# Unit-end tasks of a relative-position MLP spread over steps, and feature stores moved to the second stage

## The chip, the cores and the metric

The kernel runs on one core of one Trainium2 chip. The metric is device time in microseconds (us), as the median of several executions. The engines are TensorE (PE; its weight loads are shown as PEld), VectorE (DVE), ScalarE (ACT), GpSimd (POOL) and SyncE (SP), which here only issues DMAs. Each engine runs its own instruction list in order; semaphores alone tie the lists together.

## The reference, cut to what matters

Two layers follow each other on an input of 2 x 512 x 32 x 32. The first is an attention with deformed key positions, the second a group-norm attention that the change does not touch. In the first layer each of 16 (batch, group) pairs has 64 keys, whose positions `vgrid` are predicted from the queries, and 1024 queries. The bias of every query and key pair comes from a small MLP on their distance:

```
pos  = grid_q[:, :, None, :] - grid_kv[:, None, :, :]        # 2 numbers for each query and key
bias = sign(pos) * log1p(abs(pos))
bias = relu(bias @ cpb_w1 + cpb_b1)                          # 2 -> 128
bias = relu(bias @ cpb_w2 + cpb_b2)                          # 128 -> 128
bias = bias @ cpb_w3 + cpb_b3                                # 128 -> 1
attn = softmax(q @ k + bias);  out = attn @ v
```

The keys and values are sampled bilinearly from the image at `vgrid`; a weight of a sample is a product of two hats, `min(|d|-1, 0)` in x times the same in y.

## The kernel before, in words

**Stages.** Each stage is a block of its own: all engines meet at its end before any goes on. The first stage normalizes, makes q, predicts the positions, makes the features `log_f * sign_f` (split into three bf16 parts in `ft`), the hat weights `wt` and the sampled keys and values. The second stage computes the bias MLP and the softmax of the 16 pairs ("units"). The stages after it (output projection, MLP of layer 0, then layer 1) are untouched.

**Hats of the first stage.** For eight rounds `i`, ACT makes two absolute distances (L347) into a ring of four buffers. DVE turns each into a hat with a `tensor_scalar` (L472), into `ring_v` and `ring_p`. The even one is multiplied with the x hat by DVE (L476), the odd one by POOL (L504). DVE also does one step of the feature split in each of the rounds 0 to 4 (L444 to L456). PE samples batch 0 (L288) after round 3 and batch 1 after round 7.

**Stores.** The split features go to DRAM (`feat_x`, `feat_y`, L218 and L221) and are read back as broadcast columns `col_x`, `col_y` (`load_columns`, L115 and L119, 24 DMAs for one unit). SP issues in this order: 9 stores of quarter 0, a wait until they landed, the columns of units 0 and 1, 18 stores of quarters 1 to 3, a wait until they landed, end of the stage.

**Second stage.** A unit has 32 steps, a step two keys (`jb`) by 1024 queries (two halves `ih`); there are 512 steps. In step s POOL adds columns to `xr` (L813), two steps ahead. PE does `first` (L594, four row groups at once, into `p1`), `second` (L606 to L608: three matmuls for each of four halves, into a ring of three PSUM banks) and `third` (L618, into `sim`). ACT does `hi` (L689, two of 1024 columns from `p1`) and the relus of jb 0 (L695). DVE does `lo` (L753, two, from `p1` and `h1h`) and the relus of jb 1 (L761). `first(s+3)` may not write `p1` before `lo(s+2)` has read it. PE's order in an iteration s is `second(s,0)`, `second(s,1)`, `first(s+2)`, `seed` (L628, in m = 1 only), `third(s-1)`, then the task of a unit's end if m says so (m is the step within the unit).

**Unit end.** The softmax of unit r-1 is worked off in the first steps of unit r: copy `sim` to `sims` (ACT L702) between the two `hi` of m = 1; transpose (`turn`, PE L638) at the end of m = 1; max and shift from PSUM (DVE L769, L771) ahead of the `lo` of m = 2; exp (ACT L707) behind the relus of m = 2; sum, reciprocal, product (DVE L776, L778, L782) between `lo` and relus of m = 3; transpose back (PE L647) at the end of m = 4; its copy (ACT L713) ahead of the `hi` of m = 5; the value products (PE L655), one at the end of m = 6 and one at the end of m = 8; their copies (ACT L719) ahead of the `hi` of m = 7 and m = 9. The transposes and value products take banks of the same ring of three, in the order of `uses_of_ring`; `wait_for_bank` waits until the use three places earlier has been read. The last unit's end has no step to hide in and runs as a chain.

Of the kernel before, what the change touches and what calls it, by code (L numbers as in the profile page):

```python
# [53 lines left out]
def deformable_then_attention(nc, x_d, small_d, const_d, qw_d, kw_d, vw_d, ow_d, w1_d, w2_d, qkw_d, vpw_d,  # L54
# [9 lines left out]
    with outer:  # L64
# [29 lines left out]
        with ExitStack() as l0:  # L94
# [3 lines left out]
            w1s = sb(l0, "w1s", [P, P], bf16)  # L98
            col_x = sb(l0, "col_x", [P, 2, STEPS, WW], bf16)
# [4 lines left out]
            COLS_IN = 4 * 2 * len(SPLIT_ROWS) * 16  # L104

# [17 lines left out]
            with ExitStack() as a:  # L123
# [8 lines left out]
                ft = sb(a, "ft", [P, 3, 8, 2, 32], bf16)  # L132
# [56 lines left out]
                stored_first = sem(a, "stored_first")  # L189
                stored_rest = sem(a, "stored_rest")  # L190
                w1_steps = sem(a, "w1_steps")
                distance_done = sem(a, "distance_done")
                hat_done = sem(a, "hat_done")
                weights_even = sem(a, "weights_even")
# [7 lines left out]
                def _(sp):  # L202
# [10 lines left out]
                    for nh in range(4):  # L213
                        landed = stored_first if nh == 0 else stored_rest
                        for k in range(3):
                            if nh == 0:
                                sp.wait_ge(split_ready, k + 1)
                            sp.dma_start(feat_x[k, nh::4, :, :].rearrange("c p i -> p c i"), ft[:, k, nh::4, 0, :]  # L218
                                         ).then_inc(landed, 16)
                            for ih in range(2):  # L220
                                sp.dma_start(feat_y[k, ih, nh::4, :, :].rearrange("c p i -> p c i"),  # L221
                                             ft[:, k, nh::4, 1, ih * HH // 2:(ih + 1) * HH // 2]).then_inc(landed, 16)
                        if nh == 0:
                            sp.wait_ge(stored_first, 9 * 16)
                            load_columns(sp, 0)
                            load_columns(sp, 1)
                    sp.wait_ge(stored_rest, 27 * 16)
# [82 lines left out]
                def _(act):  # L310
# [32 lines left out]
                    for k in range(8 * B):  # L343
                        b, t = k // 8, k % 8
                        if k >= 4:
                            act.wait_ge(hat_done, k - 2)
                        nc.scalar.activation(image(ring_y[k % 4], 0), image(th_y, b), ACT.Abs, bias=co("neg_iy", t, t + 1)  # L347
                                             ).then_inc(distance_done, 1)
                    for b in range(B):
# [10 lines left out]
                def _(dve):  # L360
# [106 lines left out]
                    for i in range(4 * B):  # L467
                        for k, ring in ((2 * i, ring_v), (2 * i + 1, ring_p)):
                            dve.wait_ge(distance_done, k + 2)
                            if i >= 2:  # L470
                                dve.wait_ge(weights_even if k % 2 == 0 else weights_odd, i - 1)
                            nc.vector.tensor_scalar(ring[i % 2], ring_y[k % 4], -1.0, 0.0, ALU.add, ALU.min  # L472
                                                    ).then_inc(hat_done, 1)
                        dve.wait_ge(hat_done, 2 * i + 2)
                        b, t = i // 4, 2 * (i % 4)
                        nc.vector.tensor_tensor(image(wt[:, t, :], b), image(ring_v[i % 2], 0), image(hx, b), ALU.mult  # L476
                                                ).then_inc(weights_even, 1)
                        split_features(i)
# [11 lines left out]
                def _(pool):  # L490
# [10 lines left out]
                    for i in range(4 * B):  # L501
                        b, t = i // 4, 2 * (i % 4) + 1
                        pool.wait_ge(hat_done, 2 * i + 3)
# [1004 lines left out]
```

## Time and profile before

| what | us |
|---|---|
| median of 3 runs | 3510.62 (3509.58 to 3511.28) |
| the profiled execution's own time | 3511.65 |
| its span, first to last instruction | 3509.9 |
| PE / PEld / DVE busy | 3356.8 / 2018.4 / 2520.2 |
| ACT / POOL busy | 2120.8 / 764.6 |
| first stage | 0 to about 117 |
| second stage | about 117 to 2472 |

A matmul's end is modelled in these profiles, and matmuls overlap: PE's busy time is not PE at its peak. The distance from one start to the next is the better measure. A timeline row gives start, duration, engine, line, operation, output and inputs; a number in brackets is the engine's idle time just before the row, and behind the arrow the engine, tile and line that ended it. PEclk is the clock that TensorE was granted, 1.00 for 2.4 GHz and 0.50 for 1.2 GHz.

### The profile page before, as it was taken

Reading aid. Unit: us, or ns where it says so; the run is one execution under the profiler, and the core shown is the slowest. Engines: PE = TensorE matmul, PEld = TensorE weight load, DVE = VectorE, ACT = ScalarE, POOL = GpSimd, SP = SyncE. Lnnn points to the kernel's source line nnn. Section 1 sums busy time; section 2 is a strip of 40 time slices with the busy share of each in tenths; the row PEclk is TensorE's granted clock in tenths of the full one; section 3 lists DMA queues with packets and bytes.
Section 4 is the critical chain, followed back from the end, with each engine's and each line's share of the span. In section 5 each row is a group of like instructions: output and inputs, shape, how many; then the busy total and the mean of one; then the engine's idle time right before and its main releaser. Section 6 shows DMA issues by size and latency. Waiting matters only on the chain. (4 is left out here: it accounts for less than half of the span.)

```text
span 3509.9 us, 51021 instructions
## 1 busy us (share of the span) xinstructions
PE 3356.8 (96%) x18742; PEld 2018.4 (58%) x18742; DVE 2520.2 (72%) x3101; ACT 2120.8 (60%) x2812; POOL 764.6 (22%) x699
## 2 busy tenths in 40 slices
PE   6799999999999999999999999999999999999999
PEld 3455555555555555555555555555488875774676
DVE  7587887878878788787887878778533344663664
ACT  4477777777777677676777777777222223551553
POOL 2222222222222222222222222222111101330232
PEclk8899999999999999999999999999999999999999
DMA  2000000000000000000000000000200001001010
GB/s 80 6 2 1 2 1 2 2 1 2 1 2 2 1 2 1 2 2 1 2 1 2 2 1 2 1 1 1 84 16 27 19 0 34 22 19 42 19 37 25
DMA packets 24948, 40.90 MB, mean 12 GB/s; under 512 B 12048, under 2 KB 16656, under 8 KB 23696
## 3 DMA queue, kind: packets, MB, share of 16 engines
q1 hardware_dynamic: 24720, 37.80, 3.7%
q8 instruction: 150, 2.46, 0.3%
q14 instruction: 78, 0.64, 0.1%
HBM read 20.62 MB, written 4.59 MB: 7 GB/s over the span
## 5 line engine op out<-in xcount | busy, mean ns | idle before, releaser
L753 DVE SCALAR_TENSOR_TENSOR h1l<-p,h1h 128x1024 fp32r<-128x1024 f32 x1024 | 1207.4, 1219 | 383.2 <-ACT h1h L689 383.2
L689 ACT ACTIVATE h1h<-p 128x1024 fp32r<-128x1024 f32 x1024 | 996.1, 1023 | 478.8 <-PE p L594 478.5
L813 POOL TENSOR_TENSOR xr<-col_x,col_y 128x512 bf16<-128x512 bf16 x512 | 540.3, 1055 | 1813.7 <-PE p L594 1787.5
L606 PE MATMUL ring<-h1h,w2h 128*128 128x512 f32 x2048 | 866.6, 423 | 45.7 <-ACT h L695 41.6
L608 PE MATMUL ring<-h1h,w2l 128*128 128x512 f32 x2048 | 802.2, 392 | 0.0
L607 PE MATMUL ring<-h1l,w2h 128*128 128x512 f32 x2048 | 801.4, 391 | 0.0
L761 DVE TENSOR_SCALAR h<-ring,small 128x512 f32<-128x512 f32 x1024 | 717.6, 743 | 4.6 <-PE ring L608 4.6
L695 ACT ACTIVATE h<-ring,small 128x512 f32<-128x512 f32 x1024 | 698.6, 689 | 27.2 <-PE ring L608 24.6
L606 PEld LDWEIGHTS ring<-h1h,w2h 128*128 128x128 f32 x2048 | 384.1, 188 | 541.7 <-issue 411.8
L618 PE MATMUL sim<-h,small 128*32 128x512 f32 x4096 | 545.5, 605 | 0.0
L608 PEld LDWEIGHTS ring<-h1h,w2l 128*128 128x128 f32 x2048 | 385.1, 188 | 88.7
L607 PEld LDWEIGHTS ring<-h1l,w2h 128*128 128x128 f32 x2048 | 386.1, 189 | 61.5
L1411 POOL TENSOR_SCALAR pr<-pr,rinv 128x1024 f32<-128x1024 f32 x128 | 143.9, 1124 | 525.9 <-DVE rinv L1363 525.9
L594 PE MATMUL p<-xr,w1s 32*128 32x512 bf16 x2048 | 202.5, 385 | 40.7 <-DVE h1l L753 21.2
L1381 DVE TENSOR_REDUCE rmax<-ps 128x1 f32<-128x1024 f32 x128 | 156.5, 1223 | 111.5 <-PE ps L1182 111.5
L974 ACT ACTIVATE gl<-pa,small 128x512 f32<-128x512 f32 x64 | 44.1, 689 | 242.7 <-PE pa L907 242.7
L594 PEld LDWEIGHTS p<-xr,w1s 32*128 32x128 bf16 x2048 | 53.5, 91 | 225.3 <-issue 207.3
L1295 ACT ACTIVATE pr<-ps,rmx 128x1024 f32<-128x1024 f32 x128 | 142.3, 1111 | 59.4 <-DVE rmx L1385 58.6
L1016 DVE TENSOR_TENSOR hdl<-gl,hdh 128x512 fp32r<-128x512 f32 x64 | 45.6, 712 | 169.4 <-ACT hdh L980 167.5
L618 PEld LDWEIGHTS sim<-h,small 128*32 128x32 f32 x4096 | 80.7, 108 | 126.3 <-issue 126.3
L1193 PE MATMUL pp_<-const,pr 128*128 128x128 f32 x1024 | 141.3, 282 | 4.3 <-DVE ao L1354 4.1
L1193 PEld LDWEIGHTS pp_<-const,pr 128*128 128x128 f32 x1024 | 111.3, 142 | 27.0 <-issue 26.0
(176 smaller groups left out, 2755.6 us busy)
## 6 DMA issues: line engine op xcount, KB each, us to landing
raw<-in_w SPq DMA_DIRECT2D x16, 512.0 KB, 4.5
xs<-in_x SPq DMA_DIRECT2D x4, 1024.0 KB, 9.0
qhl<-qlo SPq DMA_DIRECT2D x16, 256.0 KB, 4.0
khh<-khh SPq DMA_DIRECT2D x16, 256.0 KB, 4.5
kll<-kll SPq DMA_DIRECT2D x16, 256.0 KB, 5.1
out<-xs SPq DMA_DIRECT2D x16, 256.0 KB, 2.0
ao<-in_qkw SPq DMA_DIRECT2D x1, 2048.0 KB, 8.1
ow<-in_ow SPq DMA_DIRECT2D x1, 1024.0 KB, 14.2
```

The costliest lines, as they stand in the source:

```text
L594: mm = nc.tensor.matmul(p1[:, g // 2, (g % 2) * HALF:(g % 2 + 1) * HALF], w1s[32 * g:32 * g + 32, :], xr[32 * g:32 * g + 32, s % 2, :, :]. ...
L606: nc.tensor.matmul(o, w2h[:, :], h1h[:, u, cols], start=True, stop=False)
L607: nc.tensor.matmul(o, w2h[:, :], h1l[:, u, cols], start=False, stop=False)
L608: nc.tensor.matmul(o, w2l[:, :], h1h[:, u, cols], start=False, stop=True).then_inc(l2_done, 1)
L618: mm = nc.tensor.matmul(sim[row:row + 32, :], small[:, at:at + 32], h2[:, s % 2, jb, ih, :], start=False, stop=(m == STEPS - 1), skip_grou ...
L689: nc.scalar.activation(h1h[:, 2 * (s % 2) + jb, :], p1[:, jb, :], ACT.Relu).then_inc(hi_done, 1)
L695: nc.scalar.activation(h2[:, s % 2, 0, ih, :], bank("half", s, 0, ih), ACT.Relu, bias=sm("cpb_b2")).then_inc(relu_a, 1)
L753: nc.vector.scalar_tensor_tensor(out=h1l[:, u, :], in0=p1[:, jb, :], scalar=0.0, in1=h1h[:, u, :].bitcast(fp32), op0=ALU.max, op1=ALU.subt ...
L761: nc.vector.tensor_scalar(h2[:, s % 2, 1, ih, :], bank("half", s, 1, ih), sm("cpb_b2"), 0.0, ALU.add, ALU.max).then_inc(relu_b, 1)
L813: nc.gpsimd.tensor_tensor(xr[:, s % 2, :, :], col_x[:, r % 2, m, :][:, None, :].to_broadcast([P, HH // 2, WW]), col_y[:, r % 2, m, :][:, : ...
L1193: mm = nc.tensor.transpose(pp_[:, st // 4, (st % 4) * P:(st % 4 + 1) * P], pr[:, u % 4, st * P:(st + 1) * P], ident)
L1381: nc.vector.tensor_reduce(rmax[:, w], ps[:, u % 2, :], X, ALU.max, negate=True).then_inc(max_found, 1)
```

## The change

- Unit end: every task has a step of its own and stands behind the relus on ACT and DVE: copy of `sim` m = 1, transpose and a new copy of the logits from PSUM to SBUF (`copy_logits`, ACT) m = 2, max m = 3, shift m = 4, exp m = 5, sum m = 6, reciprocal and product m = 7, transpose back and its copy m = 9, values m = 10. Max and shift read the SBUF copy.
- PE issues the two transposes between `second(s,0)` and `second(s,1)`, and both value products in one go between `second(s,1)` and `first(s+2)`. One value copy stays on ACT, the other goes to DVE. The ring's order follows.
- First stage: the odd hat is made by ACT as relu(1 - |d|), and its product with the x hat is done by DVE with a factor of -1; POOL has no product left there.
- The 9 stores of quarter 0 and the columns of unit 0 stay in the first stage; the columns of unit 1, the 18 other stores and the wait for them go to the start of the second stage on SP. `ft` lives through both stages.

The diff, cut to its core (left margins shortened):

```diff
+stored_first = sem(l0, "stored_first")
+stored_rest = sem(l0, "stored_rest")
+def store_features(sp, nh, k, landed):
+    sp.dma_start(feat_x[k, nh::4, :, :].rearrange("c p i -> p c i"), ft[:, k, nh::4, 0, :]).then_inc(landed, 16)
+    for ih in range(2):
+        sp.dma_start(feat_y[k, ih, nh::4, :, :].rearrange("c p i -> p c i"),
+                     ft[:, k, nh::4, 1, ih * HH // 2:(ih + 1) * HH // 2]).then_inc(landed, 16)
...
-    stored_first = sem(a, "stored_first")
-    stored_rest = sem(a, "stored_rest")
...
+    up_done = sem(a, "up_done")
...
-        for nh in range(4):
-            landed = stored_first if nh == 0 else stored_rest
-            for k in range(3):
-                if nh == 0:
-                    sp.wait_ge(split_ready, k + 1)
-                sp.dma_start(feat_x[k, nh::4, :, :].rearrange("c p i -> p c i"), ft[:, k, nh::4, 0, :]
-                             ).then_inc(landed, 16)
-                for ih in range(2):
-                    sp.dma_start(feat_y[k, ih, nh::4, :, :].rearrange("c p i -> p c i"),
-                                 ft[:, k, nh::4, 1, ih * HH // 2:(ih + 1) * HH // 2]).then_inc(landed, 16)
-            if nh == 0:
-                sp.wait_ge(stored_first, 9 * 16)
-                load_columns(sp, 0)
-                load_columns(sp, 1)
-        sp.wait_ge(stored_rest, 27 * 16)
+        for k in range(3):
+            sp.wait_ge(split_ready, k + 1)
+            store_features(sp, 0, k, stored_first)
+        sp.wait_ge(stored_first, 9 * 16)
+        load_columns(sp, 0)
...
-            b, t = k // 8, k % 8
+            b, t, i = k // 8, k % 8, k // 2
             if k >= 4:
-                act.wait_ge(hat_done, k - 2)
+                act.wait_ge(*((hat_done, i) if k % 2 == 0 else (up_done, i - 1)))
...
+            if k % 2 == 1:
+                act.wait_ge(distance_done, k + 2)
+                if i >= 2:
+                    act.wait_ge(weights_odd, i - 1)
+                nc.scalar.activation(ring_p[i % 2], ring_y[k % 4], ACT.Relu, bias=1.0, scale=-1.0
+                                     ).then_inc(up_done, 1)
...
         for i in range(4 * B):
-            for k, ring in ((2 * i, ring_v), (2 * i + 1, ring_p)):
-                dve.wait_ge(distance_done, k + 2)
-                if i >= 2:
-                    dve.wait_ge(weights_even if k % 2 == 0 else weights_odd, i - 1)
-                nc.vector.tensor_scalar(ring[i % 2], ring_y[k % 4], -1.0, 0.0, ALU.add, ALU.min
-                                        ).then_inc(hat_done, 1)
-            dve.wait_ge(hat_done, 2 * i + 2)
...
+            dve.wait_ge(distance_done, 2 * i + 2)
+            if i >= 2:
+                dve.wait_ge(weights_even, i - 1)
+            nc.vector.tensor_scalar(ring_v[i % 2], ring_y[2 * i % 4], -1.0, 0.0, ALU.add, ALU.min
+                                    ).then_inc(hat_done, 1)
+            dve.wait_ge(hat_done, i + 2)
+            dve.wait_ge(up_done, i + 1)
+            nc.vector.scalar_tensor_tensor(out=image(wt[:, t + 1, :], b), in0=image(ring_p[i % 2], 0), scalar=-1.0,
+                                           in1=image(hx, b), op0=ALU.mult, op1=ALU.mult).then_inc(weights_odd, 1)
...
-        for i in range(4 * B):
-            b, t = i // 4, 2 * (i % 4) + 1
-            pool.wait_ge(hat_done, 2 * i + 3)
-            nc.gpsimd.tensor_tensor(image(wt[:, t, :], b), image(ring_p[i % 2], 0), image(hx, b), ALU.mult
-                                    ).then_inc(weights_odd, 1)
...
-    ao_done = sem(bctx, "ao_done")
+    ao_done_a = sem(bctx, "ao_done_a")
+    ao_done_b = sem(bctx, "ao_done_b")
...
-    TURN, TURN_BACK, VALUES = 1, 4, (6, 8)
+    COPY_SIM, TURN, MAX, SHIFT, EXP, SUM, NORM, TURN_BACK, VALUES = 1, 2, 3, 4, 5, 6, 7, 9, 10
...
-            order += [("half", s, jb, ih) for jb in range(2) for ih in range(2)]
+            order += [("half", s, 0, ih) for ih in range(2)]
             if r > 0:
-                order += {TURN: [("turn", r)], TURN_BACK: [("back", r)], VALUES[0]: [("value", r, 0)],
-                          VALUES[1]: [("value", r, 1)]}.get(m, [])
+                order += {TURN: [("turn", r)], TURN_BACK: [("back", r)]}.get(m, [])
+            order += [("half", s, 1, ih) for ih in range(2)]
+            if r > 0 and m == VALUES:
+                order += [("value", r, ih) for ih in range(2)]
...
     def _(sp):
+        load_columns(sp, 1)
+        for nh in range(1, 4):
+            for k in range(3):
+                store_features(sp, nh, k, stored_rest)
+        sp.wait_ge(stored_rest, 27 * 16)
...
-                pe.wait_ge(shifted, before[1])
+                pe.wait_ge(logits_copied, before[1])
...
-                pe.wait_ge(ao_done, 2 * before[1] - 1 + before[2])
+                pe.wait_ge(ao_done_b if before[2] else ao_done_a, before[1])
...
-        def values(r, ih):
-            if ih == 0:
-                pe.wait_ge(pt_copied, r)
-            wait_for_bank("value", r, ih)
+        def values(r):
+            pe.wait_ge(pt_copied, r)
+            wait_for_bank("value", r, 0)
+            wait_for_bank("value", r, 1)
...
-            nc.tensor.matmul(bank("value", r, ih)[pp * DH:(pp + 1) * DH, :],
-                             vall[ih * J:(ih + 1) * J, n, pp * DH:(pp + 1) * DH],
-                             pts[ih * J:(ih + 1) * J, :], start=True, stop=True).then_inc(pv_done, 1)
+            for ih in range(2):
+                nc.tensor.matmul(bank("value", r, ih)[pp * DH:(pp + 1) * DH, :],
+                                 vall[ih * J:(ih + 1) * J, n, pp * DH:(pp + 1) * DH],
+                                 pts[ih * J:(ih + 1) * J, :], start=True, stop=True).then_inc(pv_done, 1)
...
+            if r > 0 and m == TURN:
+                turn(r)
+            if r > 0 and m == TURN_BACK:
+                turn_back(r)
...
+            if r > 0 and m == VALUES:
+                values(r)
...
-            if r > 0:
-                if m == TURN:
-                    turn(r)
-                if m == TURN_BACK:
-                    turn_back(r)
-                if m in VALUES:
-                    values(r, VALUES.index(m))
...
-        values(UNITS, 0)
-        values(UNITS, 1)
+        values(UNITS)
...
+        def copy_logits(r):
+            act.wait_ge(turned, r)
+            if r >= 2:
+                act.wait_ge(shifted, r - 1)
+            nc.scalar.activation(logits[:, :, :].rearrange("p a j -> p (a j)"), bank("turn", r), ACT.Copy
+                                 ).then_inc(logits_copied, 1)
...
-        def copy_out(r, ih):
-            act.wait_ge(pv_done, 2 * r - 1 + ih)
+        def copy_out(r):
+            act.wait_ge(pv_done, 2 * r - 1)
...
-            nc.scalar.activation(ao[rr, n, ih * HALF:(ih + 1) * HALF], bank("value", r, ih)[rr, :], ACT.Copy
-                                 ).then_inc(ao_done, 1)
+            nc.scalar.activation(ao[rr, n, 0:HALF], bank("value", r, 0)[rr, :], ACT.Copy).then_inc(ao_done_a, 1)
...
-            if r > 0:
-                if m == TURN_BACK + 1:
-                    copy_pt(r)
-                if m - 1 in VALUES:
-                    copy_out(r, VALUES.index(m - 1))
...
-            if r > 0 and m == TURN:
-                copy_sim(r)
-            if s + 1 < ALL_STEPS:
...
-            if r > 0 and m == TURN + 1:
-                exp(r)
+            if r > 0:
+                if m == COPY_SIM:
+                    copy_sim(r)
+                if m == TURN:
+                    copy_logits(r)
+                if m == EXP:
+                    exp(r)
+                if m == TURN_BACK:
+                    copy_pt(r)
+                if m == VALUES:
+                    copy_out(r)
...
+        copy_logits(UNITS)
...
-        copy_out(UNITS, 0)
-        copy_out(UNITS, 1)
+        copy_out(UNITS)
...
+        def find_max(r):
+            dve.wait_ge(logits_copied, r)
+            if r >= 2:
+                dve.wait_ge(shifted, r - 1)
+            nc.vector.tensor_reduce(negm[:, :], logits[:, :, :], X, ALU.max, negate=True).then_inc(max_done, 1)
         def shift(r):
-            dve.wait_ge(turned, r)
+            dve.wait_ge(max_done, r)
...
-            logits = bank("turn", r).rearrange("p (a j) -> p a j", j=J)
-            nc.vector.tensor_reduce(negm[:, :], logits, X, ALU.max, negate=True).then_inc(max_done, 1)
-            dve.wait_ge(max_done, r)
-            nc.vector.tensor_tensor(prob[:, :, :], logits, negm[:, :, None].to_broadcast([P, 8, J]), ALU.add
-                                    ).then_inc(shifted, 1)
-        def norm(r):
+            nc.vector.tensor_tensor(prob[:, :, :], logits[:, :, :], negm[:, :, None].to_broadcast([P, 8, J]),
+                                    ALU.add).then_inc(shifted, 1)
+        def find_sum(r):
...
+        def norm(r):
...
+        def copy_out(r):
+            dve.wait_ge(pv_done, 2 * r)
+            n, pp = (r - 1) // 2, (r - 1) % 2
+            rr = slice(pp * DH, (pp + 1) * DH)
+            nc.vector.tensor_copy(ao[rr, n, HALF:T], bank("value", r, 1)[rr, :]).then_inc(ao_done_b, 1)
...
-            if r > 0 and m == TURN + 1:
-                shift(r)
...
-            if r > 0 and m == TURN + 2:
-                norm(r)
...
+            if r > 0:
+                if m == MAX:
+                    find_max(r)
+                if m == SHIFT:
+                    shift(r)
+                if m == SUM:
+                    find_sum(r)
+                if m == NORM:
+                    norm(r)
+                if m == VALUES:
+                    copy_out(r)
+        find_max(UNITS)
...
+        find_sum(UNITS)
...
+        copy_out(UNITS)
```

## Rows read from the trace of the kernel before

**Rows 1.** Line L769, one instruction for each unit end: duration, first and last start.

```profile
L769 DVE TENSOR_REDUCE negm<-ring x15: 691/692/692, 273.6 to 2326.0; 128x8 f32<-128x512 f32 x15
```

**Rows 2.** Timeline, a step without a task (261.71 to 265.98) and the next.

```profile
261.71 0.39 PE L594 MATMUL p<-xr,w1s 32*128 32x512 bf16 x4
262.15 1.95 ACT L689 ACTIVATE h1h<-p 128x1024 fp32r<-128x1024 f32 x2 [1.02 <-PE p L594]
262.20 1.04 POOL L813 TENSOR_TENSOR xr<-col_x,col_y 128x512 bf16<-128x512 bf16 x1 [3.23 <-PE p L594]
263.21 2.36 DVE L753 SCALAR_TENSOR_TENSOR h1l<-p,h1h 128x1024 fp32r<-128x1024 f32 x2 [0.60 <-ACT h1h L689]
264.03 1.38 ACT L695 ACTIVATE h<-ring,small 128x512 f32<-128x512 f32 x2
265.48 1.40 DVE L761 TENSOR_SCALAR h<-ring,small 128x512 f32<-128x512 f32 x2
265.98 0.39 PE L594 MATMUL p<-xr,w1s 32*128 32x512 bf16 x4
```

**Rows 3.** Timeline, m = 1 to m = 3: seed, transpose, shift ahead of the lo.

```profile
270.57 0.39 PE L594 MATMUL p<-xr,w1s 32*128 32x512 bf16 x4
272.90 0.66 PE L638 MATMUL ring<-const,sims 128*128 128x128 f32 x4
273.31 0.48 PE L606 MATMUL ring<-h1h,w2h 128*128 128x512 f32 x1
277.42 0.40 PE L594 MATMUL p<-xr,w1s 32*128 32x512 bf16 x4 [0.64 <-DVE h1l L753]
```

**Rows 4.** Timeline, a value product alone, its copy ahead of the hi.

```profile
296.93 0.39 PE L594 MATMUL p<-xr,w1s 32*128 32x512 bf16 x4
298.25 1.07 PE L655 MATMUL ring<-pts,vall 64*64 64x512 f32 x2
299.25 0.50 PE L606 MATMUL ring<-h1h,w2h 128*128 128x512 f32 x1
303.40 0.40 PE L594 MATMUL p<-xr,w1s 32*128 32x512 bf16 x4
```

**Rows 5.** Timeline, end of the last unit: both value products, their copies.

```profile
2469.36 1.97 PE L655 MATMUL ring<-pts,vall 64*64 64x512 f32 x4 [0.69 <-ACT pts L713]
2471.36 1.08 ACT L719 ACTIVATE ao<-ring 64x512 f32<-64x512 f32 x2 [2.05 <-PE ring L655]
```

**Rows 6.** Windows, the last unit's end: us, busy us by engine, PEclk, DMA share, GB/s.

```profile
2466.00:2472.50 6.50, 3.08 (x8) 1.00 (x8) 1.43 (x3) 1.67 (x3) 0.00 (x0) 0.56 0.00 0
```

**Rows 7.** Timeline, the tenth unit end's product beside POOL.

```profile
1600.85 1.04 POOL L813 TENSOR_TENSOR xr<-col_x,col_y 128x512 bf16<-128x512 bf16 x1 [3.23 <-PE p L594]
1601.00 1.44 DVE L782 TENSOR_TENSOR probn<-prob,prob_sum 128x512 f32<-128x512 f32 x1 [0.23 <-DVE prob_sum L778]
```

**Rows 8.** Timeline of the first hat round: DVE's hat and product, POOL's product.

```profile
69.26 0.43 DVE L472 TENSOR_SCALAR xn<-xn 128x512 f32<-128x512 f32 x1 [0.19 <-ACT xn L347]
70.21 0.68 DVE L476 TENSOR_TENSOR ao<-xn 128x512 f32<-128x512 f32 x1
70.38 1.64 POOL L504 TENSOR_TENSOR ao<-xn 128x512 f32<-128x512 f32 x1 [52.77 <-DVE xn L472]
70.82 1.76 DVE L444 TENSOR_TENSOR xn<-xn 128x512 f32<-128x512 f32 x1
```

**Rows 9.** Timeline of the first stage's end: distances, sampling, last store, next stage.

```profile
68.50 3.78 ACT L347 ACTIVATE xn<-xn,const 128x512 f32<-128x512 f32 x6 [2.84 <-DVE xn L463]
91.07 5.50 PE L288 MATMUL pt<-ao,xnt 128*64 128x64 f32 x128 [4.77 <-POOL ao L504]
100.38 0.60 ACT L356 ACTIVATE vall<-pq 128x512 f32<-128x512 f32 x1 [1.19 <-PE pq L304]
114.53 0.98 SPq L221 DMA_DIRECT2D feat_y<-ft  x2
117.12 3.09 POOL L813 TENSOR_TENSOR xr<-col_x,col_y 128x512 bf16<-128x512 bf16 x3 [26.20 <-POOLq L123]
```

More of the change, by code:

```diff
@@ L98, in deformable_then_attention @@
             w1s = sb(l0, "w1s", [P, P], bf16)
+            ft = sb(l0, "ft", [P, 3, 8, 2, 32], bf16)
             col_x = sb(l0, "col_x", [P, 2, STEPS, WW], bf16)
@@ L131, in deformable_then_attention @@
                 kv = sb(a, "kv", [P, NCH, 2, J])
-                ft = sb(a, "ft", [P, 3, 8, 2, 32], bf16)
                 key = sb(a, "key", [P, 8, 2])
@@ L515, in deformable_then_attention @@
                 sims = sb(bctx, "sims", [P, HALF])
+                logits = sb(bctx, "logits", [P, 8, J])
                 negm = sb(bctx, "negm", [P, 8])
@@ L536, in deformable_then_attention @@
                 turned = sem(bctx, "turned")
+                logits_copied = sem(bctx, "logits_copied")
                 max_done = sem(bctx, "max_done")
```

## The prediction

> **What bounds the kernel now.** I read the timeline of the second stage first, since it holds two thirds of the span. A step without a task shows a closed pattern [rows 2]: `first` starts at 261.71 and again at 265.98, so a step is 4.27 us. PE has no waits in it, so PE bounds it. All offsets below count from that `first`. ACT: both `hi` from 0.44, relus from 2.32 to 3.70, then idle 1.02 until the next `hi`. DVE: both `lo` from 1.50 to 3.86, relus from 3.77 to 5.17, then idle 0.60 until the next `lo` at 5.77. POOL holds `xr` from 0.49 to 1.53. Second, line L769, which runs once in each unit [rows 1]: (2326.0 - 273.6) / 14 = 146.6 us a unit. 32 clean steps are 136.6, so a unit's end costs 10.0, and that is what the change works on, 15 times; the last unit's end is a chain of its own.
>
> Third, the timeline of one unit's end. `first` at 270.57 to transpose at 272.90 is 2.33 [rows 3]; the same stretch without a seed is 296.93 to 298.25 = 1.32 [rows 4]; the seed is 1.0 of PE's work. The transpose takes 272.90 to 273.31, 0.4. A value product alone takes 298.25 to 299.25, 1.0. PE's own work in a unit's end is thus 1.0 + 2 x 0.4 + 2 x 1.0 = 3.8, and 6.2 are stalls. Their cause: the tasks stand ahead of `hi` or `lo`, where the loop `first`, `hi`, `lo`, next `first` has little to spare (`lo` ends at 3.86; `first` wants it by 4.27). The step with max and shift is 270.57 to 277.42 = 6.85, and PE waits 0.64 for the `lo` in it [rows 3]; the step with a value copy ahead of the `hi` is 296.93 to 303.40 = 6.47, 2.2 over a clean one of which 1.0 is the product [rows 4].
>
> Fourth, the end of the first stage [rows 9]: ACT's last copy ends at 100.98, SP's last store is issued until 115.51, and the second stage starts at 117.12. For 16.1 us every engine waits for SP's queue. Before that PE's sampling of batch 1 (91.07) waits for POOL's last hat product.
>
> **Part 1, ACT's tasks behind the relus.** Copy of `sim`, logits copy, exp and copy of the transposed back are instructions of 128x512 like a relu, 0.69 (1.38 for two [rows 2]). From 3.70 they end by 4.39, and the next `hi` comes at 4.71: nothing each. The seed needs the copy of `sim` at 4.27 + 0.32 = 4.59: 0.2 to spare. The logits copy is new work, hidden in that gap; if it were not, it would cost up to 0.69.
>
> **Part 2, DVE's tasks behind the relus.** They have 0.60, and `first` has 4.27 - 3.86 = 0.41 for a late `lo`. Behind the `lo` of the 277.42 step PE starts about 0.15 after DVE's end, so 0.26 is usable. Max and sum (0.69 [rows 1]) make the next `lo` 0.09 late: nothing. Reciprocal and product are about 0.9 with their gap, and shift 0.7, but these two meet POOL. In the tenth unit the product started at 1601.00, POOL's `xr` at 1600.85; the product took 1.44 and ended 0.55 after POOL did [rows 7]. Both its inputs are in SBUF. In the new place it always starts inside POOL's 0.49 to 1.53 (DVE's relus end at 5.17 - 4.27 = 0.90), and so does the shift, which now reads an SBUF copy in place of PSUM. Each then ends at 1.53 + 0.55 = 2.08 where the `lo` wants to start at 1.50: 0.58 late, 0.26 hidden, 0.3 on PE. Bounds: 0 if POOL yields, 0.9 if nothing absorbs it. Two of them: 0.6 a unit.
>
> The Trainium skill, SBUF — State Buffer, section Who interferes with whom, says a DVE instruction with two SBUF inputs contends with a GpSimd one that reads SBUF, the later one blocking whole, and that `tensor_reduce` never does on trn2. That speaks against this change for the shift, as the row does for the product. If the two reductions blocked as well, against the page, the sum would be 15 x 2 x 0.3 = 9 us worse; no row of before shows one starting inside POOL's time.
>
> **Part 3, PE.** Seed 1.0, as before. A transpose between the halves of `second` is 0.4 plus two changes of weights pattern: from `first` to the next fp32 matmul is 1.32 - 1.0 = 0.32 for a work of like size, so I take 0.1 for each as an estimate: 0.6 (0.4 to 0.9), twice: 1.2. The ring: behind the transpose, half (1,0) needs relu (0,0) read, at 3.0; it starts at 3.3 or later, so no wait. The next step's first half needs the logits copy, at 4.3; it starts at 6.0.
>
> Values in one go: the second product's bank was used by half (1,0), whose DVE relu ends at about 4.51, plus 0.1 for the semaphore: PE waits from 4.27 to 4.61, 0.34. Do the two run side by side? They use different row groups. At the last unit's end four records (two products) took 1.97 [rows 5] while the clock was 0.56 of full over that stretch [rows 6]; one product at the full clock takes 1.0. At half that is 2.0 for one, and both were done in 1.97. So together 1.0, and 1.3 with the wait; 2.3 if they came one after the other. Their copies (ACT about 0.6, DVE about 0.7) start when the products end at 5.6 + 0.1; ACT's is over at 6.3 while the next `hi` wanted 5.6 + 0.44 = 6.04, 0.2 late, which the 0.26 of the loop takes up.
>
> A unit's end after: 1.0 + 1.2 + 1.3 + 0.6 = 4.1, and 0.2 for small waits I don't see: 4.3, against 10.0. Saved 5.7 x 15 = 85.5 us. Bounds: 3.6 (no contention) to 5.5 (values partly serial, waits of the ring), 68 to 96 us.
>
> **Part 4, stores to the second stage.** 24 column loads and 18 stores leave SP's first-stage list. The end at 100.98 is then followed by the meeting alone. After the last store 1.6 us passed, of which landing is the most; I give the meeting 0.4 (0 to 1.6). Gain 15.7. The 24 loads of unit 0 must be there by then: they follow the last quarter-0 store, as before, and the 48 loads plus 18 stores took up to 115.5, so 24 alone are done well ahead. In the second stage SP's queue has only the 24 loads and 18 stores ahead of its first wait, for which it has unit 0's 137 us; unit 1's columns are wanted 137 us later too. POOL's first `xr` no longer waits. Without that cover, a late column load would stall once, a few us.
>
> **Part 5, hats.** POOL's product takes 1.64 and holds DVE up: the feature step behind it took 1.76 [rows 8] where the like product takes 0.68. A round took (91.07 - 70.38) / 8 = 2.6. After, ACT does three of 0.63 [rows 9] and waits once for its own result, 2.0 a round; DVE does a hat of 0.43, two products that follow each other at 0.61 (70.21 to 70.82) and, in five rounds, a feature step of 0.4 to 0.68 more: 2.1 to 2.3, else 1.7. The first product waits for ACT's relu, at about 70.7; five rounds of 2.25 and three of 2.0, less the overlap of the last, end near 86. Before, 91.07. Gain 5.0 (2 to 6), as sampling and what follows (9.9 us) keep their length.
>
> **Part 6, last unit.** The chain gets the logits copy, +0.7; the two value copies run side by side, -0.4 (1.08 for both now [rows 5]): +0.3.
>
> **Sum.** 85.5 + 15.7 + 5.0 - 0.3 = 105.9. The profiled execution took 3511.65 (span 3509.9 and 1.75 around it), so 3405.7; the median shown lies 1.0 lower, so 3405.
>
> **Rivals.**
> A, slower: the tasks don't fit behind the relus either, since the loop through `p1` has only 0.26 to spare. Every one of the ten task instructions then costs what a value copy costs now, 2.2 - 1.0 = 1.2: 12 + 3.5 of PE's work = 15.5 a unit, 5.5 x 15 = 83 worse, less 21 of the first stage: 3510 + 62 = 3572. It decides from 11.4 a unit (10.0 + 21/15), 0.8 a task. For it: the stalls of today. Against it: the idle 1.02 and 0.60 sit exactly there. 2%.
> B, POOL and DVE: all four DVE tasks block and end 0.9 late (1.44 + the rest), little absorbed: 4 x 0.9 - 0.6 = 3.0 more a unit, 45 less gain: 3450. For it: [rows 7]; against: only two have two SBUF inputs. 10%.
> C, the first stage's gain is absent: its end waits for something else (a table load of ACT for each relu among the distances, or column loads): -20: 3425. 8%.
> D, the values run one after the other: +15: 3420. Against it [rows 5]. 5%.
>
> **How the numbers follow.** The forecast (3390 to 3415) has 75%. The range that holds it 8 in 10, with the bounds of C and D, is 3390 to 3427. A change of 0.2% is 7 us, about what a measurement tells from none. A and what I do not see on its side make slower 0.03; between, 0.01; faster 0.96.
>
> **What would show it.** Right: L769 or its like at a pitch of 141; second stage start near 96.5; the shift at 1.2 to 1.5 us beside a running `xr`, max at 0.7; four value records in 1.1. Wrong: PE waits for ACT's relus or `lo` in the task steps over 0.5 us; a pitch over 143; ACT table loads among the hats; value records over 2 us.

## The result, and the profile after

The changed kernel takes 3396.38 us (median of 4 runs, 3393.55 to 3397.21), beside 3510.1 us for the kernel before: a ratio of 0.9675, 95% interval 0.9659 to 0.9692, 113.7 us less. The forecast was 3405 us, 106 less. A second measurement, with the last experiments, gave 3396.84 and a ratio of 0.9677.

First the line that runs once in each unit, now L783 (duration, first and last start):

```profile
L783 DVE TENSOR_REDUCE negm<-logits x15: 677/681/682, 258.4 to 2226.1; 128x8 f32<-128x512 f32 x15
```

Against [rows 1]: (2226.1 - 258.4) / 14 = 140.55 us a unit, before 146.6. A step without a task is 4.273 in both kernels, 32 of them 136.7, so a unit's end costs 3.8 and not 9.9. Over 15 units that is 91 us.

The timeline of the unit end's steps m = 3 to m = 7 in the changed kernel shows which of them cost anything (L603 is `first`; the step's length is the distance to the next `first`):

```profile
398.42 0.39 PE L603 MATMUL p<-xr,w1s 32*128 32x512 bf16 x4
398.92 1.04 POOL L849 TENSOR_TENSOR xr<-col_x,col_y 128x512 bf16<-128x512 bf16 x1 [3.24 <-PE p L603]
399.23 0.68 DVE L783 TENSOR_REDUCE negm<-logits 128x8 f32<-128x512 f32 x1
...
402.69 0.39 PE L603 MATMUL p<-xr,w1s 32*128 32x512 bf16 x4
403.19 1.04 POOL L849 TENSOR_TENSOR xr<-col_x,col_y 128x512 bf16<-128x512 bf16 x1 [3.23 <-PE p L603]
403.51 1.26 DVE L789 TENSOR_TENSOR prob<-logits,negm 128x512 f32<-128x512 f32 x1
...
407.19 0.40 PE L603 MATMUL p<-xr,w1s 32*128 32x512 bf16 x4 [0.15 <-DVE h1l L768]
...
415.74 0.39 PE L603 MATMUL p<-xr,w1s 32*128 32x512 bf16 x4
416.23 1.04 POOL L849 TENSOR_TENSOR xr<-col_x,col_y 128x512 bf16<-128x512 bf16 x1 [3.23 <-PE p L603]
...
416.79 1.03 DVE L802 TENSOR_TENSOR probn<-prob,prob_sum 128x512 f32<-128x512 f32 x1
...
420.23 0.40 PE L603 MATMUL p<-xr,w1s 32*128 32x512 bf16 x4 [0.16 <-DVE h1l L768]
```

The max starts 0.31 into POOL's `xr` and takes 0.68, undisturbed; its step is 398.42 to 402.69 = 4.27, free. The shift starts as deep inside `xr`, takes 1.26 and ends 0.54 after POOL does, as in [rows 7]; its step is 402.69 to 407.19 = 4.50. The product starts later in `xr`, takes 1.03, ends 0.55 after POOL, and its step is 4.49. Where [rows 3] had PE wait 0.64 for the `lo`, it waits 0.15 and 0.16.

The transpose and the value products in their new places:

```profile
251.33 0.60 PE L647 MATMUL ring<-const,sims 128*128 128x128 f32 x4
251.68 0.48 PE L615 MATMUL ring<-h1h,w2h 128*128 128x512 f32 x1
...
429.63 1.08 PE L665 MATMUL ring<-pts,vall 64*64 64x512 f32 x4 [0.32 <-DVE h L776]
430.64 0.40 PE L603 MATMUL p<-xr,w1s 32*128 32x512 bf16 x4
430.71 0.59 ACT L734 ACTIVATE ao<-ring 64x512 f32<-64x512 f32 x1 [2.04 <-PE ring L665]
430.75 0.69 DVE L810 COPY ao<-ring 64x512 f32<-64x512 f32 x1 [0.61 <-PE ring L665]
```

The four records of both value products take 1.08 together, `first` follows 1.01 after their start: two products take the time of one in [rows 4]. PE waits 0.32 for a relu of DVE before it can start them.

The end of the first stage:

```profile
86.17 3.95 PE L285 MATMUL pt<-ao,xnt 128*64 128x64 f32 x128 [2.27 <-DVE ao L481]
93.92 0.60 ACT L359 ACTIVATE vall<-pq 128x512 f32<-128x512 f32 x1 [1.19 <-PE pq L301]
...
94.82 3.09 POOL L849 TENSOR_TENSOR xr<-col_x,col_y 128x512 bf16<-128x512 bf16 x3 [77.12 <-POOLq L132]
```

Against [rows 9], sampling of batch 1 starts at 86.17 (91.07), the last copy ends at 94.52 (100.98), and the second stage starts 0.3 later at 94.82 (117.12). That is 22.3 us less.

### The profile page after: what moved, and what is told of

Read it like the earlier page. It is cut to its first block and busy times, and to the rows that moved or that the text cites. A ratio compares the mean times of both kernels' runs of the same rounds, so it can differ in the third digit from the quotient of the medians.

```text
span 3394.5 us, 51075 instructions
## 1 busy us (share of the span) xinstructions
PE 3316.9 (98%) x18742; PEld 2017.3 (59%) x18742; DVE 2537.3 (75%) x3117; ACT 2130.9 (63%) x2820; POOL 744.0 (22%) x691
## 3 DMA queue, kind: packets, MB, share of 16 engines
HBM read 20.62 MB, written 4.59 MB: 7 GB/s over the span
## 5 line engine op out<-in xcount | busy, mean ns | idle before, releaser
L849 POOL TENSOR_TENSOR xr<-col_x,col_y 128x512 bf16<-128x512 bf16 x512 | 533.3, 1042 | 1780.8 <-PE p L603 1703.6
L603 PE MATMUL p<-xr,w1s 32*128 32x512 bf16 x2048 | 202.1, 385 | 10.4 <-DVE h1l L768 8.3
L603 PEld LDWEIGHTS p<-xr,w1s 32*128 32x128 bf16 x2048 | 52.2, 91 | 199.2 <-issue 197.0
L1229 PE MATMUL pp_<-const,pr 128*128 128x128 f32 x1024 | 140.5, 280 | 4.3 <-DVE ao L1390 4.0
```

The lines of the kernel that those rows point to most:

```text
L603: mm = nc.tensor.matmul(p1[:, g // 2, (g % 2) * HALF:(g % 2 + 1) * HALF], w1s[32 * g:32 * g + 32, :], xr[32 * g:32 * g + 32, s % 2, :, :]. ...
L849: nc.gpsimd.tensor_tensor(xr[:, s % 2, :, :], col_x[:, r % 2, m, :][:, None, :].to_broadcast([P, HH // 2, WW]), col_y[:, r % 2, m, :][:, : ...
L1229: mm = nc.tensor.transpose(pp_[:, st // 4, (st % 4) * P:(st % 4 + 1) * P], pr[:, u % 4, st * P:(st + 1) * P], ident)
```

## The experiments

**The parts alone.** Three kernels take the change apart. The first moves the stores only:

```diff
-                    for nh in range(4):            # SP, first stage: all 27 stores, columns of units 0 and 1
+                    for k in range(3): ...         # 9 stores of quarter 0, then the columns of unit 0
+                    load_columns(sp, 1)            # SP, second stage
+                    (18 stores, wait for them)
```

> The kernel before with the stores alone changed: SP keeps the 9 stores of quarter 0 and unit 0's columns in the first stage; unit 1's columns, 18 stores and the wait for them stand at the start of the second stage. Theory: the first stage then ends with ACT's last copy (100.98 us in the trace of before) plus a meeting of about 0.3 us, so the second stage starts near 101.3 instead of 117.12: 15.8 us less, 3494. Rival: the stage's end waits for something else as well (landing of unit 0's columns): at most 5 us less, 3505.

Measured: 3493.36, ratio 0.9952 (0.9936 to 0.9969), 16.9 less. Its trace has the last copy and the next stage as expected, 101.24 to 101.52:

```profile
100.64 0.60 ACT L352 ACTIVATE vall<-pq 128x512 f32<-128x512 f32 x1 [1.19 <-PE pq L300]
...
101.52 3.09 POOL L813 TENSOR_TENSOR xr<-col_x,col_y 128x512 bf16<-128x512 bf16 x3 [10.34 <-POOLq L132]
```

The second stage starts 15.6 earlier than in the kernel before. SP's queue alone held the end of the stage; nothing else was behind it.

The second changes the hats only:

```diff
-                            nc.vector.tensor_scalar(ring[i % 2], ...)      # odd hat on DVE
-                        nc.gpsimd.tensor_tensor(image(wt[:, t, :], b), ...) # its product on POOL
+                            nc.scalar.activation(ring_p[i % 2], ring_y[k % 4], ACT.Relu, bias=1.0, scale=-1.0)
+                        nc.vector.scalar_tensor_tensor(out=image(wt[:, t + 1, :], b), ...)
```

> The kernel before with the hats alone changed (odd hat by ACT, its product by DVE, POOL has none). Theory: the compute of the first stage ends about 6 us earlier, but SP's queue still closes the stage, and it only moves with the feature split, whose last step comes 2.4 us earlier (first column load at 84.69 in the trace of after, 87.13 before): 2.4 us less, 3508. Rival: the whole gain of compute shows, 5 to 6 us less, 3504.

Measured: 3505.9, ratio 0.9988 (0.9978 to 0.9997), 4.4 less, with 1 to 8 inside the interval, so the time does not part 2.4 from 5 or 6. The trace does. It ran with a first part of the stage 2.2 us later than the one of before, so I count from the first hat of the rounds (L115 is the first column load):

```profile
71.44 0.43 DVE L479 TENSOR_SCALAR xn<-xn 128x512 f32<-128x512 f32 x1 [0.19 <-ACT xn L348]
86.54 0.32 SPq L115 DMA_DIRECT2D col_x<-feat_x  x1
116.50 3.09 POOL L818 TENSOR_TENSOR xr<-col_x,col_y 128x512 bf16<-128x512 bf16 x3 [98.71 <-POOLq L123]
```

From the first hat to the second stage are 45.1 us, where before had 117.12 - 69.26 = 47.9 [rows 8, 9]: 2.8 less, as SP's queue moved (first column load 15.1 after the first hat, before 17.9), though ACT's last copy was over at 96.63. With both parts it is 94.82 - 69.34 = 25.5, 22.4 less than before; with the stores alone it is 32.0, 15.9 less. By the traces the two parts of the first stage are thus not additive, 15.9 + 2.8 against 22.4: the hats' further gain shows only with SP's queue out of the way. The times of the runs (16.9 and 4.4) are too coarse to show that.

The third has the first stage of before and the unit ends of after.

> The first stage of before with the second stage of after (without the stores at its start): only the unit ends are changed. Theory: the parts add up: 15 units at 140.5 instead of 146.6 give 91, the last unit's chain 0.3 more in our favour: 3419. Rival: part of the 91 us came with the first stage (a warmer clock, less waiting for columns): over 3425.

Measured: 3417.82, ratio 0.9738 (0.9722 to 0.9754), 92.4 less. With the first stage's 22.3 that makes 114.7, against 113.7 for all. The parts add up. A unit is 140.5 as in the changed kernel, (2247.6 - 280.3) / 14. The expectation has the last unit's chain with the wrong sign: it is 0.3 longer, as the prediction had it, and not shorter.

**Why the unit end got cheap: PE's order alone.** The kernel before with nothing changed but the place of three calls in PE's list, and the order of the ring's banks that follows from it:

```diff
                         second(s, 0)
+                        if r > 0 and m == TURN_BACK:      # m = 4
+                            turn_back(r)
                         second(s, 1)
+                        if r > 0 and m in VALUES:         # m = 6 and 8, still one product each
+                            values(r, VALUES.index(m))
                         if s + 2 < ALL_STEPS:
                             first(s + 2)
...
-                            if m == TURN_BACK:
-                                turn_back(r)
-                            if m in VALUES:
-                                values(r, VALUES.index(m))
```

> The kernel before in which only PE's own order is changed: the transpose back stands between the halves of second in m = 4, and each value product (still one in m = 6, one in m = 8) between second and first(s+2); ACT's and DVE's lists are untouched, so copy_pt and copy_out still stand ahead of the hi of m = 5, 7, 9. Theory P (what stalls is ACT waiting for a late PE task, and ahead of the hi of m + 1 is the same place as behind the relus of m): the stalls of 1.4 at the transposed back copy and 1.2 at each value copy go: 3.8 a unit, 57 us less, 3453. Rival L (my prediction's wording: the tasks' place ahead of hi is what costs): nothing of the stall goes, at most 10 us less, over 3500.

Measured: 3446.56, ratio 0.9817 (0.9801 to 0.9833), 63.7 less. The unit is 142.26 us, (2267.7 - 276.0) / 14; the timeline shows the transposed back copy and a value product:

```profile
L772 DVE TENSOR_REDUCE negm<-ring x15: 691/691/692, 276.0 to 2267.7; 128x8 f32<-128x512 f32 x15
...
286.88 0.60 PE L650 MATMUL ring<-const,probn 128*128 128x128 f32 x4
...
287.67 0.59 ACT L716 ACTIVATE pts<-ring 128x512 f32<-128x512 f32 x1
...
293.21 0.39 PE L597 MATMUL p<-xr,w1s 32*128 32x512 bf16 x4
297.47 1.07 PE L658 MATMUL ring<-pts,vall 64*64 64x512 f32 x2
298.47 0.39 PE L597 MATMUL p<-xr,w1s 32*128 32x512 bf16 x4
```

ACT's list is the old one, `pts` still "ahead of the `hi` of m = 5". But that place is the same as "behind the relus of m = 4"; in a list there is nothing between them. What changed is when PE delivers: the transpose (from 286.88) is issued between the halves of `second`, so the copy has its data when its turn comes, and the step with a value product is 293.21 to 298.47 = 5.26, PE's own 1.0 over a clean one, where it was 6.47 [rows 4]. So 4.3 of the 6.0 us saved in a unit come with three calls of PE's list; I expected 3.8.

The place of a task is not worth nothing, though. The copy of `sim`, still between the two `hi` of m = 1, makes its step 4.59 in this run as in the kernel before, and 4.27 in the changed kernel, where it stands behind the relus: 0.3 of the 1.7 left. Another 1.1 lie in the step with seed, transpose, max and shift, 6.85 here and 5.76 in the changed kernel; there the change moves the transpose, the max and the shift at once, and no run parts them.

**The reverse.** The changed kernel with both transposes put back behind `third`:

```diff
-                        if r > 0 and m == TURN: turn(r)            # between second(s, 0) and second(s, 1)
-                        if r > 0 and m == TURN_BACK: turn_back(r)
                         ...
                             third(s - 1)
+                        if r > 0 and m == TURN: turn(r)
+                        if r > 0 and m == TURN_BACK: turn_back(r)
```

> The changed kernel in which PE issues both transposes at the end of the iteration (behind third, as before the change), with ACT's copies where the change has them, behind the relus of m = 2 and m = 9. Theory P (a copy that waits for a late PE task holds up the next hi): 1.3 us for each, as the transposed back copy cost before, 2 x 1.3 x 15 = 39 more: 3435. Rival L (behind the relus suffices): within 3 us of 3396.

Measured: 3441.34, ratio 0.9804 (0.9789 to 0.9819), 45 more than the changed kernel.

```profile
L785 DVE TENSOR_REDUCE negm<-logits x15: 674/675/676, 259.3 to 2269.1; 128x8 f32<-128x512 f32 x15
...
252.12 0.39 PE L605 MATMUL p<-xr,w1s 32*128 32x512 bf16 x4
...
254.13 0.60 ACT L719 ACTIVATE logits<-ring 128x512 f32<-128x512 f32 x1 [2.58 <-PE ring L649]
254.62 1.94 ACT L699 ACTIVATE h1h<-p 128x1024 fp32r<-128x1024 f32 x2
...
258.18 0.40 PE L605 MATMUL p<-xr,w1s 32*128 32x512 bf16 x4
```

ACT waits 2.58 for the transpose, where 1.02 is its gap in a clean step, with the next `hi` behind the copy; that `hi` starts 2.5 after `first` and not 0.44 [rows 2]; the step is 6.06. A unit is (2269.1 - 259.3) / 14 = 143.56, 3.0 more (2.6 expected). By the distances between `first`, the first transpose costs 1.3 of it as expected and the second 1.6: the step behind its late copy is the one with the value products, and it grows from 5.67 to 7.73. A copy behind the relus in a step of its own is as dear as before if PE is late.

Only the values put back behind `third` (both still in one go):

> The changed kernel in which PE issues the two value products in one go at the end of the iteration m = 10, behind third, and not between second and first(s+2). Theory P: the wait of 0.34 for the bank goes, but ACT's and DVE's copies behind the relus then wait for the products with hi and lo queued behind them: 1.0 for PE's work and 1.2 of stall as a value copy cost before, 2.2 instead of 1.4 a unit: 0.8 x 15 = 12 more, 3408. Rival: only the PE work counts, 1.0 instead of 1.4: 6 less, 3390.

Measured: 3409.73, ratio 0.9717 (0.9702 to 0.9732), 13.4 more than the changed kernel.

```profile
430.04 0.39 PE L603 MATMUL p<-xr,w1s 32*128 32x512 bf16 x4
431.36 1.08 PE L665 MATMUL ring<-pts,vall 64*64 64x512 f32 x4
432.47 0.59 ACT L734 ACTIVATE ao<-ring 64x512 f32<-64x512 f32 x1 [3.01 <-PE ring L665]
...
435.65 0.50 PE L615 MATMUL ring<-h1h,w2h 128*128 128x512 f32 x1 [0.88 <-ACT h L703]
436.65 0.40 PE L603 MATMUL p<-xr,w1s 32*128 32x512 bf16 x4
```

The wait of 0.32 for DVE's relu has gone, and the step is 6.61, 2.34 over a clean one, as the relus come so late that PE waits for their banks.

**DVE and POOL.** The changed kernel, with POOL's `xr` moved beside the `lo`:

```diff
-                            pool.wait_ge(l1_done, s - 1)
+                            pool.wait_ge(lo_done, 2 * s - 3)
```

> The changed kernel in which POOL's xr waits for the first lo of the step two before (lo_done) in place of first (l1_done), so that it runs beside DVE's lo, whose first input is in PSUM, and no longer beside the shift and the product of the softmax. Theory (the two DVE products with both inputs in SBUF wait for POOL, 0.22 us on PE each in the trace of after): both stalls go, 0.44 x 15 = 6.6 us less than the changed kernel, 3390; shift 0.69 instead of 1.27. Rival: the 0.22 is DVE's full list and not POOL: no change, 3396. If POOL's xr came too late for PE, it would be slower than 3396.

Measured: 3389.11, ratio 0.9656 (0.9643 to 0.967). The shift takes 0.68 and the step has no wait:

```profile
401.84 0.39 PE L603 MATMUL p<-xr,w1s 32*128 32x512 bf16 x4
402.66 0.68 DVE L789 TENSOR_TENSOR prob<-logits,negm 128x512 f32<-128x512 f32 x1
...
404.64 1.04 POOL L849 TENSOR_TENSOR xr<-col_x,col_y 128x512 bf16<-128x512 bf16 x1 [3.23 <-DVE h1l L768]
406.11 0.39 PE L603 MATMUL p<-xr,w1s 32*128 32x512 bf16 x4
```

The other way to the same end leaves POOL and moves DVE's four tasks between `lo` and relus:

```diff
                             lo(s + 1, 1)
+                        (find_max, shift, find_sum, norm by m)
                         for ih in range(2):
                             relu(s, ih)
-                        (find_max, shift, find_sum, norm by m)
```

> The changed kernel in which max, shift, sum and reciprocal with product stand between DVE's lo and its relus of the same step m, not behind the relus. Theory (what counts is DVE's idle 0.6 a step and whether POOL holds the port, not the side of the relus): the tasks run from 3.77 us after first, POOL's xr from 4.76, so nothing blocks, the relus have time until their banks are wanted: the two stalls of 0.22 go, 3390. Rival (my prediction: behind the relus is what makes the tasks free): the late relus hold the ring's banks back, each of the four tasks costs 0.3 to 0.6, 18 to 36 us more, 3414 to 3432.

Measured: 3387.38, ratio 0.9654 (0.9641 to 0.9667). The side of the relus is not what makes the tasks free:

```profile
406.23 0.39 PE L603 MATMUL p<-xr,w1s 32*128 32x512 bf16 x4
...
410.01 0.68 DVE L794 TENSOR_REDUCE prob_sum<-prob 128x8 f32<-128x512 f32 x1
410.50 0.39 PE L603 MATMUL p<-xr,w1s 32*128 32x512 bf16 x4
410.60 1.40 DVE L776 TENSOR_SCALAR h<-ring,small 128x512 f32<-128x512 f32 x2
```

The sum here stands ahead of the relus, and the step is still 4.27. Both variants have units of 140.07, 0.48 under the changed kernel's; they are the two fastest kernels of the study, and their times don't differ by what these runs can tell.

> POOL's xr under lo and DVE's four tasks between lo and relus, together. Theory (each removes the same two stalls of 0.22 a unit): no more than either alone, 3387 to 3390. Rival (they removed different stalls): another 6.6 less, 3382. Third: the product now meets xr again, since both stand behind the first lo: 3390 to 3396.

Measured: 3390.85, ratio 0.9659 (0.9646 to 0.9672), units 140.08. Nothing is added: both remove the same two stalls.

> The changed kernel itself on the chip of these runs, so that differences of 0.2% stand against it: 3396 within 2 us; both placings under it by 6 to 9, two in a step over it by 11.

Measured: 3396.84, ratio 0.9677 (0.9664 to 0.969). The variants are 6 to 9 us better than it. The intervals of the ratios touch or overlap, but no run of a variant (3386.56 to 3390.96) reaches one of the changed kernel (3393.55 to 3397.21), and the pitch of the unit, 0.48 us in each of 15, gives 7 us by itself.

**Two tasks in a step.**

```diff
-                COPY_SIM, TURN, MAX, SHIFT, EXP, SUM, NORM, TURN_BACK, VALUES = 1, 2, 3, 4, 5, 6, 7, 9, 10
+                COPY_SIM, TURN, MAX, SHIFT, EXP, SUM, NORM, TURN_BACK, VALUES = 1, 2, 3, 3, 5, 7, 7, 9, 10
```

> The changed kernel in which max and shift share the step m = 3 and sum, reciprocal and product share m = 7, all still behind the relus. Theory (DVE has 0.60 idle a step and first can take 0.26 more of lateness): max from 0.90 to 1.58, shift to 2.2, the next lo 0.7 late, 0.44 on PE; sum, reciprocal and product to 2.5, 1.0 late, 0.72 on PE; 1.16 a unit where the changed kernel has 0.44: 0.72 x 15 = 11 more, 3407. Rival (a step of its own is worth nothing, the delay is made up in the steps behind): 3396.

Measured: 3403.81, ratio 0.9697 (0.9682 to 0.9712), 7.0 more than the changed kernel on the same chip; units 141.07, 0.52 more (0.72 expected), which is 8 us over 15 units.

```profile
418.42 0.39 PE L603 MATMUL p<-xr,w1s 32*128 32x512 bf16 x4
419.24 0.68 DVE L794 TENSOR_REDUCE prob_sum<-prob 128x8 f32<-128x512 f32 x1
...
420.19 0.69 DVE L802 TENSOR_TENSOR probn<-prob,prob_sum 128x512 f32<-128x512 f32 x1
420.80 2.35 DVE L768 SCALAR_TENSOR_TENSOR h1l<-p,h1h 128x1024 fp32r<-128x1024 f32 x2
423.29 0.40 PE L603 MATMUL p<-xr,w1s 32*128 32x512 bf16 x4 [0.54 <-DVE h1l L768]
```

The step costs 0.60. The product comes after POOL is done and takes 0.69, so it no longer pays for that. The `lo` starts 2.38 after `first` and not 1.50, 0.88 late, of which the loop takes up 0.28. A step of its own for each DVE task is worth 7 us of the 114.

## Why the prediction was right, and where not

- **Direction, size, place of the gain**: right. 3405 forecast, 3396.4 measured; units 85.5 forecast, 91 measured; first stage 20.7 forecast, 22.3 measured. The forecast was 7.7 short: 5.5 in the units, 1.6 in the first stage, the rest within the scatter of the other stages (below).
- **A clean step of 4.27 with DVE idle 0.60, 0.26 of it more to be late in**: held. Max, sum, exp and ACT's three copies cost nothing on PE. That the 0.26 is an end that counts is shown by two tasks in a step, where 0.28 of the lateness was taken up and the rest came out on PE.
- **Transposes, 0.6 each**: too dear. They cost 0.48 and 0.47 (start of the first to the next matmul of `second` 0.35, with 0.1 for the change of pattern). 0.25 a unit.
- **Values in one go, 1.3**: 1.40, with the wait of 0.32 for the relu seen where it was put. The reading of [rows 5] against [rows 6] (two products in the time of one at half the clock) held at the full clock.
- **Shift and product against POOL, 0.3 each**: the mechanism held to the number (the shift ends 0.54 after POOL), PE's part was 0.22 each, a little under the forecast, since the `lo` starts 0.07 before the shift's recorded end (404.70 against 404.77) and so is 0.51 late, not 0.58. Max was free inside `xr`, so the reductions don't block. [rows 7], on which the term rests, is the one unit end of 15 in the kernel before where POOL came first; in the other 14 DVE came first and POOL was held (last section). The Trainium skill, SBUF — State Buffer, Who interferes with whom, has both (two SBUF inputs contend, `tensor_reduce` never), and the trace agrees: 1.26 against 0.68 from starts 0.32 and 0.31 into `xr`.
- **0.2 for waits not seen**: there were next to none (0.03). These four terms make 3.8 for 4.3, less 0.1 by which I had rounded the unit of before up.
- **Stores 15.7**: 15.8 by the traces, the meeting being 0.3.
- **Hats 5.0**: 4.9 until sampling starts, in part by luck. The rounds as written add up to 70.7 + 5 x 2.25 + 3 x 2.0 = 88, and "the overlap of the last" takes 2 off with no row behind it. In the trace the five rounds with a feature step took 2.16 each and the last three 1.67, 1.66 and 1.29: ACT, at 1.89 a round, had got ahead of DVE by then, so its 2.0 bound none of them. I then kept the 9.9 us behind it, and they became 8.35. Sampling itself took 3.95 in place of 5.50; the granted clock was 1.00 over it and 0.69 before, where PE had stood idle for 4.77 ahead of it and now for 2.27:

```profile
91.07:96.57 5.50, 5.50 (x129) 5.43 (x129) 0.00 (x0) 0.00 (x0) 0.00 (x0) 0.69 0.05 13
```

```profile
86.17:90.12 3.95, 3.95 (x129) 3.88 (x129) 0.28 (x1) 0.00 (x0) 0.00 (x0) 1.00 0.05 15
```

The first is the window of the kernel before, the second of the changed one (us, busy us by engine, PEclk, DMA share, GB/s). The runs tie this to the hats: in all four profiles with the hats of before the sampling took 5.50 at 0.69, with PE idle 4.3 to 4.8 ahead of it; in all nine with ACT's hats, the one with the hats alone among them, 3.95 at 1.00, with PE idle 1.0 to 2.4. Why the clock stood where it did is not shown.

- **Last unit +0.3**: from the start of its last `third` records to the next stage 11.4 against 11.1, as said.
- **The cause of the stalls, as I put it**: wrong in its wording. "The tasks stand ahead of `hi` or `lo`" does not tell anything about ACT's copies out of PSUM: behind the relus of one step is ahead of the `hi` of the next. PE's late issue was the cause there; the kernel with PE's order alone changed and the two with it put back show it from both sides. For the copy of `sim`, which stood between the two `hi`, the wording was right, and it cost 0.3. My sum came out because the change moves PE's calls as well: Part 1 takes it for granted that every input is there at 3.70 after `first`, and Part 3 asks only what PE's new order costs, not what it gives. That the inputs were there in time was in the change and not worked out in the prediction. For DVE's tasks the side of the relus does not matter either, as the variant ahead of the relus shows. That the max of before was dear because the transpose came at the very end of the iteration, with the shift in the same step, is argued and not shown; with their input there early, max and shift in one step cost 0.38 (two tasks in a step).
- **Rivals**: A (slower) did not come near: a unit's end costs 3.8 where A has 15.5; B fell by the max and the sum at 0.68 inside `xr`; C fell with 0.3 between last copy and second stage; D fell with four records in 1.08.

Not settled: in the pair of profiles the stages behind the second, which the change leaves alone, took 1034.7 us after and 1037.1 before. In all thirteen profiles of this study they lie between 1032.9 and 1037.1 with no order by kernel, and ACT's first distance of the first stage starts between 64.4 and 66.7 in the same way. The 2 us in the later stages go with the granted clock: by the traces it stood at 0.50 for 21 us of them in the profile of before, for 19 in that of after and for 12 in the shortest. I take them as scatter; why the clock differs is not shown. Not tried: the change without the logits copy (the shift would then have one input in PSUM), and the max and shift of before with an early transpose alone.

## What to carry to other kernels

In a closed loop over several engines, list for each side task the time at which its input is there, and the time at which its engine has its gap; a copy that waits for its producer with the loop's next instruction queued behind it costs the loop all of the wait that goes beyond its engine's gap and the loop's slack (here 2.58 - 1.02 - 0.26 = 1.3 us a copy), however little the engine has to do in the whole. Move the producer up before you move the consumer about: three calls in PE's list gave more than half of this gain. Before a stage's end, look at what the issuing queue still has in it that nobody needs yet; and place an operation with two SBUF inputs where GpSimd is not at work.

## What the runs showed of the hardware

- Two fp32 products of 64 x 64 by 512 columns in different row groups take 1.01 us together at the full clock; one alone takes 1.00 [rows 4].
- A DVE `tensor_tensor` with two SBUF inputs that starts inside POOL's `xr` ends 0.54 to 0.55 after POOL does, whether it starts 0.32 into it (1.26 for 0.68) or 0.55 (1.03); a reduction is not touched (0.68). When DVE starts first, POOL is the one held, 1.55 for 1.04, and DVE takes its 0.69. That was so in 14 of 15 unit ends of the kernel before:

```profile
428.54 0.69 DVE L782 TENSOR_TENSOR probn<-prob,prob_sum 128x512 f32<-128x512 f32 x1
428.59 1.55 POOL L813 TENSOR_TENSOR xr<-col_x,col_y 128x512 bf16<-128x512 bf16 x1 [3.23 <-PE p L594]
```

- DVE's `lo`, which has one input in PSUM, runs beside `xr` undisturbed: 2.35 for two with all of `xr` inside (variant with `xr` moved), as without. Moving `xr` later by 2.3 us, or DVE's tasks earlier by 1.3, was worth 7 us in 3396.
- PE's sampling of batch 1 ran at a granted clock of 1.00 with a shorter idle time ahead of it, where it had 0.69 with a longer one; that was worth 1.6 us that no term of the sum had.
